# Eight-core attention with a gated feed-forward gate: projections dealt to batches by time, sums ahead of values, reciprocals on VectorE

### Which function is being tuned?

```python
def attn(x, Wq, Wk, Wv, Wo):          # 16 heads of 64, x is [4, 4096, 1024]
    q = split_heads(x @ Wq) + pos     # cosine positional encoding, [S, 64]
    k = split_heads(x @ Wk) + pos
    v = split_heads(x @ Wv)
    scores = einsum('bhqd,bhkd->bhqk', q, k) * 1024 ** (-0.5)
    scores = where(causal_mask, -max, scores)
    out = einsum('bhqk,bhkd->bhqd', softmax(scores), v)
    return merge_heads(out) @ Wo

def ffn(x, wg, wu, wd):               # hidden size 3072, int weights times 1/127
    h = silu(einsum('bsd,hd->bsh', x, wg)) * einsum('bsd,hd->bsh', x, wu)
    return einsum('bsh,dh->bsd', h, wd)

xn = layernorm(x)
return x + attn(xn) * silu(ffn(xn))
```

### What was edited?

A table deals sums in groups of at most two steps that never cross a block, each to the batch two after its last step; in a batch the order is scores, sums, values, fill. A unit of projection is no longer cut in halves: at each batch a function takes as many of its eight parts as an even share of the time that is left allows, counted at 0.216 us for a 512-wide part, 0.109 us for a value part and 1.16 us for a batch without fill and sums. In the first projections the units go round four banks (`pf`, `av`, `sm`) in place of two. The logarithm and the two exponentials of each block leave ScalarE; VectorE takes two reciprocals of 64x512 instead, one batch after the sums were added, and scales the block one batch later.

```diff
-def pair_pieces(p, v_units):
+SUMS = [[] for _ in range(NBATCH + 2)]
+SUM_GROUP, _groups = {}, 0
+for _k in range(NSTEP):
+    if is_first(_k):
+        _ks = list(range(_k, _k + LEN[STEP[_k][1]]))
+        for _i in range(0, len(_ks), 2):
+            _group = _ks[_i:_i + 2]
+            SUM_GROUP.update({_s: _groups for _s in _group})
+            SUMS[_group[-1] // 2 + 2].append(_group)
+            _groups += 1
+
+
+def parts(unit):
+    return 1 if unit[0] in ("n", "b") else EC
+
+
+def time_of(unit):
+    return 0.109 if unit[0] == "v" else 0.216
+
+
+def pair_units(p):
 
     kq = [("k", p, g) for g in range(8)] + [("q", p, g) for g in range(NJ)]
-    v_units = list(v_units)
-    out, owed = [], None
+    out = []
     for i, u in enumerate(kq):
-        out += [[(u, 0)], [(u, 1)]]
-        if owed:
-            out[-1].append((owed, None))
-        owed = ("n", p, i // 4) if i % 4 == 3 else None
-        if v_units:
-            out.append([(v_units.pop(0), None)])
-            if owed:
-                out[-1].append((owed, None))
-                owed = None
-    if owed:
-        out.append([(owed, None)])
-    out.append([(u, None) for u in v_units[:1]] + [(("b", p, 0), None)])
-    out += [[(u, None)] for u in v_units[1:]]
-    return out
-
-
-
-STRIPS = True
-MORE = [3, 5, 11, 20, 22, 30]
-LESS = [0, 7, 13, 17, 25, 29, 31, 33]
-FIRST = pair_pieces(0, [("v", 0, c) for c in range(NT)])
+        out.append(u)
+        if i % 4 == 3:
+            out.append(("n", p, i // 4))
+    return out + [("b", p, 0)]
+
+
+def base_time(b):
+    return 1.16 + 0.216 * len(SUMS[b])
+
+
+def spread_pair(p, v_units):
+
+    batches = range(PB * p, PB * (p + 1))
+    queue, v_units = pair_units(p + 1), list(v_units)
+    n_kq, n_v = len(queue), len(v_units)
+    todo = sum(parts(u) * time_of(u) for u in queue + v_units)
+    after, open_unit = batches[0], None
+    for b in batches:
+        left = sum(base_time(x) for x in batches if x >= b)
+        room = (left + todo) / (batches[-1] - b + 1) - base_time(b)
+        if not n_v:
+            room = max(room, todo / max(1, batches[-4] - b))
+        last, ended = b == batches[-1], False
+        while queue or v_units or open_unit:
+            if open_unit is None:
+                head = queue[0] if queue else None
+                small = head is not None and head[0] in ("n", "b")
+                if small and (b >= after or last):
+                    FILL[b].append((queue.pop(0), 0, 1))
+                    todo -= 0.216
+                    after = b + 1
+                    room -= 0.216
+                    if ended and not last:
+                        break
+                    continue
+                behind = head is not None and not small and \
+                    1.0 - len(queue) / n_kq <= 1.12 * (1.0 - len(v_units) / max(1, n_v)) + 0.04
+                if head is not None and not small and (behind or not v_units):
+                    open_unit = [queue.pop(0), 0]
+                elif v_units:
+                    open_unit = [v_units.pop(0), 0]
+                else:
+                    break
+            u, lo = open_unit
+            n = parts(u) - lo if last else min(parts(u) - lo, max(0, round(room / time_of(u))))
+            if n == 0:
+                break
+            FILL[b].append((u, lo, lo + n))
+            room -= n * time_of(u)
+            todo -= n * time_of(u)
+            open_unit[1] += n
+            if open_unit[1] == parts(u):
+                if u[0] in ("k", "q"):
+                    after = b + 1
+                open_unit, ended = None, True
+    assert not queue and not v_units and open_unit is None
+
+
+def spread_out(units, batches, starts):
+
+    units, open_unit = list(units), None
+    todo = sum(parts(u) * time_of(u) for u in units)
+    for b in batches:
+        left = sum(base_time(x) for x in batches if x >= b)
+        room = (left + todo) / (batches[-1] - b + 1) - base_time(b)
+        last = b == batches[-1]
+        while units or open_unit:
+            if open_unit is None:
+                if b < starts[units[0][1]]:
+                    break
+                open_unit = [units.pop(0), 0]
+            u, lo = open_unit
+            n = parts(u) - lo if last else min(parts(u) - lo, max(0, round(room / time_of(u))))
+            if n == 0:
+                break
+            FILL[b].append((u, lo, lo + n))
+            room -= n * time_of(u)
+            todo -= n * time_of(u)
+            open_unit[1] += n
+            if open_unit[1] == parts(u):
+                open_unit = None
+    assert not units and open_unit is None
...
+FIRST = []
+_v = [("v", 0, c) for c in range(NT)]
+for _u in pair_units(0):
+    if _u[0] in ("n", "b"):
+        FIRST += [_v.pop(0), _v.pop(0)]
+    FIRST.append(_u)
+    if _u[0] in ("k", "q"):
+        FIRST.append(_v.pop(0))
+FIRST += _v
+FIRST = [(_u, 0, parts(_u)) for _u in FIRST]
+
 FILL = [[] for _ in range(NBATCH)]
 for _p in range(NP - 1):
-    _v = [("v", _p // 2 + 1, c) for c in range(16 * (_p % 2), 16 * (_p % 2) + 16)] if _p < 6 else []
-    _pieces = pair_pieces(_p + 1, _v)
-    _slots = sorted(list(range(PB)) + MORE) if _v else [b for b in range(PB) if b not in LESS]
-    for _b, _piece in zip(_slots, _pieces, strict=True):
-        FILL[PB * _p + _b] += _piece
-for _q, _at in ((0, 8), (1, 16), (2, 26)):
-    for _e in range(EC if _q < 2 else EC - 3):
-        FILL[PB * (NP - 1) + _at + _e].append((("o", _q, _e), None))
-LATE = [(("o", 2, _e), None) for _e in range(EC - 3, EC)]
-END = [(("o", 3, _e), None) for _e in range(EC)]
+    spread_pair(_p, [("v", _p // 2 + 1, c) for c in range(16 * (_p % 2), 16 * (_p % 2) + 16)]
+                if _p < 6 else [])
+STRIPS = True
+END_B = PB * (NP - 1)
+spread_out([("o", q, e) for q in range(3) for e in range(EC)][:3 * EC - 3],
+           range(END_B + 7, NBATCH), [END_B + 7, END_B + 13, END_B + 24])
+LATE = [(("o", 2, _e), 0, EC) for _e in range(EC - 3, EC)]
+END = [(("o", 3, _e), 0, EC) for _e in range(EC)]
 
 UNIT = {}
-for _piece in FIRST + FILL + [LATE, END]:
-    for _u, _half in _piece:
-        if _half in (None, 1):
-            UNIT[_u] = len(UNIT)
+for _u, _lo, _hi in FIRST + [x for f in FILL for x in f] + LATE + END:
+    if _hi == parts(_u):
+        UNIT[_u] = len(UNIT)
+N_FIRST = len(FIRST)
+BANK, BEFORE, _last = [], [], {}
+for _n in range(len(UNIT)):
+    _bank = _n % 4 if _n < N_FIRST else _n % 2
+    BANK.append(_bank)
+    BEFORE.append(_last.get(_bank))
+    _last[_bank] = _n
...
+        bank = [pf[0], pf[1], av, sm]
...
-                def fill(unit, half, strips):
+                def fill(unit, lo, hi, strips):
                     n = UNIT[unit]
-                    dst = pf[n % 2]
+                    dst = bank[BANK[n]]
                     lanes = [slice(32 * t, 32 * t + 32) for t in range(4)] if strips else [slice(0, 128)]
-                    if half in (None, 0) and n >= 2:
-                        tensor.wait_ge(fill_read, n - 1)
+                    if lo == 0 and BEFORE[n] is not None:
+                        tensor.wait_ge(fill_read, BEFORE[n] + 1)
+                    if lo == 0 and n == 2:
+                        tensor.wait_ge(g_done, 4 * EC)
...
                 def sums(ks):
 
+                    if is_first(ks[0]) and block_of(ks[0]) >= 1:
+                        tensor.wait_ge(sm_read, block_of(ks[0]))
                     n = max(len(STEP[k][3]) for k in ks)
-                    for k in ks:
-                        if opens(k) and block_of(k) >= 1:
-                            tensor.wait_ge(sm_read, block_of(k))
                     for idx in range(-n, 0):
-                        for k in ks:
+                        for i, k in enumerate(ks):
                             pieces = STEP[k][3]
                             if idx < -len(pieces):
                                 continue
                             _, q0, w, c0, _ = pieces[idx]
                             for hd in range(2):
-                                t = 2 * (k % 2) + hd
+                                t = 2 * i + hd
                                 mm = tensor.matmul(sm[32 * t:32 * t + 32, q0:q0 + w], ones[:, 0:32],
                                                    ex[k % 8][:, hd * 512 + c0:hd * 512 + c0 + w],
-                                                   start=opens(k), stop=closes(k) and idx == -1)
-                            if idx == -1:
-                                mm.then_inc(sm_done, 1)
-
-                for piece in FIRST:
-                    for unit, half in piece:
-                        fill(unit, half, False)
+                                                   start=is_first(ks[0]),
+                                                   stop=idx == -1 and (is_last(k) or is_last(k + 1)))
+                    mm.then_inc(sm_done, 1)
+
+                for unit, lo, hi in FIRST:
+                    fill(unit, lo, hi, False)
                 for b in range(NBATCH):
```

(123 more changed lines are left out.)

### Where does the old version spend its time?

The page is one execution under the profiler, slowest core; times in us unless marked ns, Lnnn a source line. Parts: engine busy times, 40 slices in busy tenths (PEclk is TensorE's granted clock), DMA queues, the critical chain, the costliest instruction groups (busy, mean ns, idle before and its releaser), DMA issues.

```text
span 1420.1 us, 37253 instructions; the slowest of 8 cores (1409.3 to 1420.1 us)
## 1 busy us (share of the span) xinstructions
PE 1271.7 (90%) x14677; PEld 596.6 (42%) x14677; DVE 594.8 (42%) x1211; ACT 735.7 (52%) x802; POOL 36.7 (3%) x62
## 2 busy tenths in 40 slices
PE   3899999999999999998989898889889887887797
PEld 1444444444444444643434444444444343332332
DVE  5736546453311113543443433543434434334445
ACT  1322122221111110088788787878788887887561
POOL 1000000000000000000000000000000000000000
PEclk9999999999999999999999999999999999998999
DMA  9344343342434432110100100000001000035976
GB/s 250 110 60 89 45 90 70 65 66 39 67 72 93 95 75 45 16 17 3 18 2 3 32 3 17 3 3 17 3 2 18 2 2 17 2 78 141 196 184 177
DMA packets 31303, 81.17 MB, mean 57 GB/s; under 512 B 3744, under 2 KB 3872, under 8 KB 31008
## 3 DMA queue, kind: packets, MB, share of 16 engines
q0 software_dynamic: 7520, 28.31, 13.3%
q1 hardware_dynamic: 23184, 50.37, 13.3%
q10 hardware_dynamic: 432, 0.10, 0.0%
HBM read 90.31 MB, written 16.78 MB: 75 GB/s over the span
## 4 chain that ended last, share of the span: by engine, by line
PE 70%; ACT 12%; issue 11%; DVE 4%; DMA 1%; ACTq 0%; DVEq 0%; POOL 0%; SPq 0%; POOLq 0%
PE sc L462 15%; ACT ex L678 9%; PE pf L507 9%; PE sc L486 8%; PE sc L553 7%; PE pf L516 6%; PE av L573 5%; PE pf L540 4%; PE av L462 4%; PE sm L462 4%; PE av L486 4%; PE sm L593 3%; ACT rs L668 2%; DVE den L845 1%; DMA wgu<-wgu 1%
## 5 line engine op out<-in xcount | busy, mean ns | idle before, releaser
L678 ACT ACTIVATE ex<-sc,bias 128x1024 bf16<-128x1024 f32 x544 | 576.6, 1110 | 217.3 <-PE sc L553 213.9
L553 PE MATMUL sc<-qq,kk 64*128 64x512 bf16 (+3 forms) x1280 | 190.3, 353 | 56.6 <-ACT ex L678 55.6
L462 PE MATMUL sc<-xn,wgu 128*128 128x512 bf16 x1024 | 229.1, 381 | 7.2 <-ACT xn L630 4.0
L507 PE MATMUL pf<-xn,wqk_s 128*32 128x512 bf16 (+1 forms) x2784 | 202.5, 389 | 5.2 <-DVE vv L787 3.5
L573 PE MATMUL av<-ex,vv 128*32 128x512 bf16 (+3 forms) x2560 | 177.1, 353 | 12.9 <-DVE ex L828 10.9
L462 PEld LDWEIGHTS sc<-xn,wgu 128*128 128x128 bf16 x1024 | 99.9, 98 | 126.8 <-issue 10.6
L516 PE MATMUL pf<-wv,xn 128*32 128x256 bf16 (+1 forms) x3328 | 134.3, 274 | 4.7 <-DVE vv L787 3.8
L593 PE MATMUL sm<-ex,ones_s 128*32 128x512 bf16 (+3 forms) x1280 | 115.7, 353 | 23.6 <-DVE den L847 22.4
L553 PEld LDWEIGHTS sc<-qq,kk 64*128 64x128 bf16 x1280 | 53.6, 93 | 196.3 <-issue 192.4
L647 ACT ACTIVATE tg<-sc 128x512 f32<-128x512 f32 x64 | 38.2, 597 | 162.9 <-PE sc L462 162.9
L486 PE MATMUL sc<-h,wd 128*128 128x512 bf16 x528 | 115.8, 379 | 0.0
(11 more groups left out here) (67 smaller groups left out, 892.3 us busy)
## 6 DMA issues: line engine op xcount, KB each, us to landing
wgu<-wgu POOLq DMA_DIRECT2D x24, 512.0 KB, 6.5
xo<-x_own SPq DMA_DIRECT2D x16, 512.0 KB, 16.5
xr<-x_oth SPq DMA_DIRECT2D x16, 512.0 KB, 5.7
g_spill<-ag SPq DMA_DIRECT2D x32, 256.0 KB, 3.6
gs<-g_spill SPq DMA_DIRECT2D x32, 256.0 KB, 8.8
xs<-x_t SPq DMA_DIRECT2D x32, 256.0 KB, 9.6
out_t<-os SPq DMA_DIRECT2D x32, 256.0 KB, 8.0
wd<-wd POOLq DMA_DIRECT2D x8, 768.0 KB, 8.4
```

Source lines behind the costliest of these rows:

```text
L462: mm = tensor.matmul(dst, wgu[hc % 4][:, first + ec * 128:first + (ec + 1) * 128], xn_group(q)[:, ec, :], start=(ec == 0), stop=(ec == EC ...
L507: mm = tensor.matmul(dst[lane, :], wqk[:, at0 + lane.start:at0 + lane.stop], xn_group(g)[:, ec, :], start=(ec == 0), stop=(ec == EC - 1))
L553: mm = tensor.matmul(sc[k % 2][:, hd * 512 + c0:hd * 512 + c0 + w], kk[p % 2][hd * 64:(hd + 1) * 64, slot * 128:(slot + 1) * 128], qq[p % ...
L678: scalar.activation(ex[k % 8][:], sc[k % 2][:], AF.Exp, scale=SM, bias=bias[:, NJ * p + j:NJ * p + j + 1]).then_inc(exp_done, 1)
```

### How long did it take before?

| | before |
|---|---|
| median time, 3 runs | 1418.47 us (1417.57 to 1420.9) |
| profiled execution: its own time, its span | 1421.62 us, 1420.1 us |
| TensorE busy | 1271.7 us (90%) |
| ScalarE busy | 735.7 us (52%) |
| VectorE busy | 594.8 us (42%) |
| exponentials of the scores (L678) | 576.6 us, 544 of 1110 ns |
| timeline, from the scores of one batch to those of the next | 909.16 to 912.19 us with a whole key unit in between, 912.19 to 914.36 us with a value unit |
| TensorE's granted clock, mean of the cores | 0.986 to 0.990 |

### Faster or slower?

New time over old: 1.0797, so slower.

The kernel after the change takes 1532.32 us (1528.84 to 1534.49, 4 runs) against 1418.59 us before (1417.57 to 1420.9, 4 runs): a ratio of 1.0797, 95% interval 1.077 to 1.0824. The change makes it 8% slower.

A forecast was written before the change was run, and what follows sets the result against it. TensorE was taken as the bound from 607 to about 1386 us, busy 85.4 of 97 us, ScalarE close behind; 1418 - 60 gained + 25 for reciprocals = 1383, predicted 1384 us, range 1350 to 1414.

The forecast's parts named there:

- The gain without reciprocals: Attention, 607 to 1386 us: about 35 us of TensorE's waits won back plus 2 to 3 from first projections' banks, about 60.
- The length of a reciprocal: VectorE, 64 reciprocals without a row: 0.69 us each like its other 64x512 passes, or say 3.5 us as iterated divide.
- the mixture: Cheap reciprocals costing nothing and iterated divides stalling TensorE 25 to 50 us, taken as about even: 25 us counted back.
- The dearer case: VectorE: reciprocals of say 3.5 us hold it about 7 us per block, stalling TensorE 25 to 50 us; about even chance.
- what a 7 us hold costs TensorE: Each block: hold outlasts two fill banks at some 2.5 us per batch; masks and bank reads stall TensorE 1 to 2 us.
- its strongest way to the slow side: Reciprocals above 4 us stall TensorE over 2.5 us in each of 32 blocks, 80 us against 60, near 1435; slower 0.14.
- The end: After the last block: with iterated divides of say 3.5 us its scaling comes late; no size given.

### Why was the prediction wrong?

The cause of the slowdown is the length of the reciprocals on VectorE. One of 64x512 takes 3.34 us, two of them hold the engine for 6.7 us at each of 32 blocks, and masks and the reads that free fill banks, on which TensorE waits, stand in the queue behind them. With the same instructions at the same places but 0.42 us long (copies in place of the divisions) the kernel took 1356.8 us in place of 1532.3.

- *The gain without reciprocals, forecast at about 60 us*: right. The kernel with copies took 63 us less than the kernel before, run beside it (1420.2 us). About 26 us of that are the new dealing, order and banks (1394 us with the reciprocals back on ScalarE), and 37 us come of taking the reciprocals off ScalarE. Under the copies TensorE's wait for exponentials was 12.1 us (55.6 before), that for denominators gone (22.4 before), and that for masks had risen from 10.9 to 27.8 us, probably since values now follow exponentials without a fill between them.
- *The length of a reciprocal*: no row of before had one. The forecast weighed 0.69 us against an iterated divide of 3.5 us, called them about even, and counted 25 us for the mixture. The dearer case held, within 5% of its length (3.34 us). But the weighing isn't what failed: with the dearer case alone the forecast's own terms give 1383 to 1408 us, still faster than before.
- *The step that failed: what a 7 us hold costs TensorE*, set at 1 to 2 us per block, 25 to 50 us in all, because two fill banks cover some batches of 2.5 us. It cost 175.6 us, or 5.5 us per block, of which 3.6 us are idle time of TensorE and 1.7 us slower matmuls (next point). In the four holds of one pair of heads (1058 to 1137 us) TensorE ran on for 2.6, 5.0, 4.3 and 3.9 us after the first reciprocal had begun, less than two batches in three of them, and then stood still for 5.13 and 4.08 us at masks and for 3.41 and 3.80 us at banks. Other pairs in the middle show nearly the same four holes. So the slack was less than reckoned, and the wait doesn't end with the hold: VectorE then works off what has piled up in its queue. In the second of these holds the reciprocals were over at 1080.39 us, but the scaling and a key unit came first and the mask only at 1082.30. The forecast kept 2.5 us in each block for its strongest way to the slow side and tied it to reciprocals above 4 us; more than that came, at 3.34 us.
- *The second step that failed: the clock, not in the sum at all*. Up to the last values' end, from 607 us to 1500 us after and to 1331.3 us with the copies, the windows read:

```profile
607.00:1500.00 893.00, 721.49 (x11561) 0.91 0.14 31
```

```profile
607.00:1331.30 724.30, 667.58 (x11562) 0.99 0.16 38
```

The columns are window and length, TensorE's busy time (count), clock, DMA share and GB/s. The second stretch is 168.7 us shorter. TensorE is idle for 171.5 us of the first and 56.7 us of the second, which makes 114.8 us; the other 53.9 us are busy time for the same matmuls, at a mean clock of 0.91 against 0.99. After a hole of 5.13 us the same 20 matmuls took 2.37 us that before it took 1.26, at a clock of 0.50. So nearly a third of the loss isn't in any wait but behind the waits.

- *The end*, called late without a number: from the last values to the end 32.9 us against 25.1 us with the copies. TensorE waited 6.9 us before the last projections for a bank whose read stood behind the last block's reciprocals and scaling.
- *Two small sums*: 1418 - 60 + 25 is 1383, where 1384 was forecast, and 80 us lost against 60 gained make 1438, where the forecast says near 1435. Neither matters here.

Rivals. That the new order exposes the masks: with the old order and the reciprocals on VectorE the kernel took 1521.4 us, 11 us less; and the kernel before, with only its reciprocals moved to VectorE, took 1529.2 us, about 110 us more than it had. That VectorE's total load does it: with the same divisions a batch apart the kernel took 1434.7 us, and with one division and a copy per block 1404.3 us, where a loss in proportion to the load would have left 1532 and some 1445 us. The unbroken hold is more than half of the loss, though perhaps not all: with the divisions a batch apart 78 us stayed, and some blocks (7 of 32) still had unbroken holds there. Against the kernel with copies, up to the last values' end, 47 us of these were idle time of TensorE (103.3 against 56.7) and 22 us slower matmuls (689.6 against 667.6 us busy); 8 us came in the end. How much single holds of 3.35 us cost, and whether still shorter pieces would win it back, wasn't tried.

### What carries over to other kernels?

Before work moves to an engine that is busy only 42% of the time, ask what waits in its queue behind the moved work and how long that can wait; here TensorE could go on for 2.6 to 5.0 us, and the hold was 6.7 us, with more passes queued up behind it. An operation without a row in the trace is to be timed by itself first. Where it can't be avoided, part it: with a batch between the two reciprocals 98 of 176 us came back, and with one in place of two 128. And where TensorE is the bound, a hole of several us is to be priced with the slow clock that follows it: here 54 us of slower matmuls for 115 us of holes.

### What did the runs show of the hardware?

- VectorE's reciprocal of f32, 64 partitions by 512, SBUF to SBUF: 3.33 to 3.35 us in every run that had one. A copy of the same tile took 0.41 to 0.42 us.
- TensorE idle for 5.13 us came back at 1.2 GHz, though it was busy from then on: clock 0.50 over 4.1 us, 0.65 over the next 2.0, then 1.00. Behind a hole of 3.80 us the clock was 0.57 over 4.0 us, then 1.00.
- With most of the idle time gone (56.7 us in place of 171.5 over the attention) the clock held: 0.99 over the attention with the copies, 0.91 after the change.
